# Four parts of 28, 28, 27 and 21 steps in a graph layer's scatter, and a load moved to ScalarE's queue

## The diff under test

The parts get 28, 28, 27 and 21 steps. The last part's sections are loaded and added up in four blocks, with a fifth for 22 tiles. In the last part, which adds up the third, five tiles come to a step instead of four (`fast_items`); the other parts keep their order, and the steps from 25 on have no tile to add. A section's first 448 rows, not 416, are left uncleared in parts 0 and 1, and the clear of the last part's sixth blocks is left out. The load of `rel` (the numbers that `pick` is made of) for the next step is issued by ScalarE after `msg_copy`, where SyncE issued it between its loads of tiles and windows.

```diff
-FLOOR = 416
+FLOOR = 448
+STEPS = (28, 28, 27, 21)
+FIRST_STEP = (0, 28, 56, 83, 104)
+CHUNKS = (5, 5, 5, 4)
+EXTRA_FIRST = (0, 25, 51, 76)
+EXTRA_COUNT = (28, 28, 28, 22)
...
+def closes(k, j):
+
+    return j == STEPS[k] - 1
...
+                    for j in range(25, STEPS[0]):
+                        body(0, j, j)
+                elif k == PARTS - 1:
+                    for j in range(1, STEPS[k]):
+                        body(k, j, q0 + j)
...
-                body(k, 25, q0 + 25)
+                    for j in range(25, STEPS[k]):
+                        body(k, j, q0 + j)
...
+            if k == PARTS - 1:
+                return fast_items(s0, j, bt)
...
+        def fast_items(s0, j, bt):
+
+            def number(m):
+                return s0 + m + min(m // 5, EXTRAS) if m >= 0 else s0 - 1
+
+            def extra_number(e):
+                return s0 + 6 * e + 5 if e >= 0 else s0 - 1
+
+            slots = ((0,), (1, 2), (3,), (4,))
+            todo = []
+            for m in (5 * (j - 1) + r for r in slots[bt]):
+                if m < NT:
+                    todo.append(("main", m // 4, m % 4, number(m), number(m - 2) + 1, number(m - 4) + 1))
+            if bt == 3 and j <= EXTRAS:
+                todo.append(("extra", j - 1, 4, extra_number(j - 1), extra_number(j - 2) + 1, extra_number(j - 2) + 1))
+            return todo
...
                     for item in items(k, j, q, bt):
                         load_rows(k, *item)
-                    if not (j == 25 and k == PARTS - 1):
+                    if not (closes(k, j) and k == PARTS - 1):
                         if bt % 2 == 1:
-                            load_run(k if j < 25 else k + 1, q + 1, bt // 2)
-                        else:
-                            load_rel(q + 1, bt // 2)
+                            load_run(k + 1 if closes(k, j) else k, q + 1, bt // 2)
...
+            def load_rel(q, g):
+                act.wait_ge(pick_ready, STEP_RUNS * (q - 1) + g + 1)
+                act.dma_start(rel[:, g, :], kit.rel_dram[bass.ds(q, 1), g, :].rearrange("o e -> (o e)").partition_broadcast(P)
+                              ).then_inc(rel_loaded[g], 16)
...
                     msg_copy(q, bt)
+                    if bt % 2 == 0 and not (k == PARTS - 1 and closes(k, j)):
+                        load_rel(q + 1, bt // 2)
...
-                if k == 1 and j == EXTRAS + 1:
-                    clear_space(act, kit, 1, kit.extra0[3], EXTRA, MAIN * P, P)
...
-        hot = sb(c, "last_hot", [P, RING, MAIN, P])
+        hot = sb(c, "last_hot", [P, RING, LAST_CHUNKS, P])
...
-        order = list(range(NT, NT + EXTRA // 2)) + list(range(NT))
+        order = list(range(NT, NT + PAIRS_LEFT)) + list(range(NT))
...
-                        sp.dma_start(held(i), at[n * STRIDE:n * STRIDE + MAIN * P, :].rearrange("(p r) d -> p (r d)", r=MAIN)
+                        sp.dma_start(held(i), at[n * STRIDE:n * STRIDE + LAST_CHUNKS * P, :].rearrange("(p r) d -> p (r d)", r=LAST_CHUNKS)
...
-                    for m in range(MAIN if n < NT else 2):
+                    for m in range(LAST_CHUNKS if n < NT else 2):
```

More of the change, by code:

```diff
@@ L125, in build_constants @@
     for k in range(PARTS):
-        last = g.memset(kit.limit[:, k, kit.extra0[k]:kit.extra0[k] + EXTRA], float(STRIDE))
+        if CHUNKS[k] < MAIN:
+            g.memset(kit.limit[:, k, 0:EXTRA_FIRST[k]], float(CHUNKS[k] * P))
+        last = g.memset(kit.limit[:, k, EXTRA_FIRST[k]:EXTRA_FIRST[k] + EXTRA_COUNT[k]], float((CHUNKS[k] + 1) * P))
     g.memset(kit.limit[:, PARTS, :], float(FLOOR))
@@ L151, in build @@
     assert Q <= P and OVER < RUN_EDGES and TAIL == 2 and GROUPS == 24 and SG % 2 == 0 and STAIL == 1
-    assert Q == PARTS * 26 and NT == 98
+    assert Q == FIRST_STEP[PARTS] and NT == 98 and EXTRA_FIRST[-1] + EXTRA_COUNT[-1] == NT
     kit = Kit()
@@ L160, in build @@
     kit.KEPT, kit.SLOTS, kit.SG = KEPT, SLOTS, SG
-    kit.PQ = Q // PARTS
     kit.ROWLEN = D + 1
-    kit.extra0 = [round(k * (NT - EXTRA) / (PARTS - 1)) for k in range(PARTS)]
+    kit.extra0 = EXTRA_FIRST
     kit.xn_dram = nc.dram_tensor("xn_rows", [NT * P, D], F32, kind="Internal").ap()
@@ L167, in build @@
     kit.rel_dram = nc.dram_tensor("rel_rows", [Q, STEP_RUNS, RUN_EDGES], BF16, kind="Internal").ap()
-    SPACE = NT * STRIDE + kit.PQ * STEP_RUNS * RUN_EDGES
+    SPACE = NT * STRIDE + max(STEPS) * STEP_RUNS * RUN_EDGES
     kit.space = [nc.dram_tensor(f"space{i}", [SPACE, kit.ROWLEN], F32, kind="Internal").ap() for i in range(2)]
@@ L488, in _ @@
             for k in range(1, PARTS):
-                last = vec.tensor_scalar(past[:, k - 1:k], col[:], float(k * kit.PQ), float(P), ALU.is_ge, ALU.mult)
+                last = vec.tensor_scalar(past[:, k - 1:k], col[:], float(FIRST_STEP[k]), float(P), ALU.is_ge, ALU.mult)
             st.wait(last)
@@ L544, in spread @@
     space, base, ROWLEN = kit.space, kit.base, kit.ROWLEN
-    N, D, Q, PQ, NT = kit.N, kit.D, kit.Q, kit.PQ, kit.NT
+    N, D, Q, NT = kit.N, kit.D, kit.Q, kit.NT
     GROUPS_A_STEP, RUN_GROUPS = kit.BATCHES, CH // BATCH
@@ L568, in spread @@
         extra_rows = sb(c, "extra_rows", [P, 2 * ROWLEN])
-        bad = hot[0:1, :, :, :].rearrange("o b m e -> o (b m e)")[:, 0:(2 * PARTS + 2) * NT].rearrange("o (a h) -> o a h", h=NT)
+        bad = hot[0:1, :, :, :].rearrange("o b m e -> o (b m e)")[:, 0:(PARTS + 4) * NT].rearrange("o (a h) -> o a h", h=NT)
         rank_bank = [ps(f"rank_ps{i}", [P, 2 * D]) for i in range(2)]
@@ L607, in steps @@
             for k in range(PARTS):
-                q0 = k * PQ
+                q0 = FIRST_STEP[k]
                 body(k, 0, q0)
@@ L637, in items @@
                 return []
-            i = q - k * PQ - 1
+            if k == PARTS - 1:
+                return fast_items(s0, j, bt)
+            i = q - FIRST_STEP[k] - 1
             if j <= EXTRAS:
@@ L642, in items @@
                 return [main, ("extra", i, 4, s + 1, s - 3, s - 3)] if bt == 3 else [main]
-            if j < 25 or bt < 2:
+            if j < 25 or j == 25 and bt < 2:
                 s = s0 + 5 * EXTRAS + 4 * (i - EXTRAS) + bt
@@ L647, in items @@
             return []
+        def fast_items(s0, j, bt):
[11 more added lines that the diff above has]
+            return todo
         def items_back(k, j, q, bt, back):
+            if k == PARTS - 1:
+                n = 4 * j + bt - back
+                return items(k, n // 4, q, n % 4) if n >= 4 else []
             if bt >= back:
                 return items(k, j, q, bt - back)
-            before = {1: 0, 2: 1, EXTRAS + 1: EXTRAS, EXTRAS + 2: EXTRAS + 1, 25: EXTRAS + 2}.get(j, 0)
+            before = {1: 0, 2: 1, EXTRAS + 1: EXTRAS, EXTRAS + 2: EXTRAS + 1, 25: EXTRAS + 2, 26: 25, 27: 26}.get(j, 0)
             return items(k, before, q - 1, bt - back + 4) if j > 0 else []
@@ L682, in load_run @@
                     for b in range(2):
-                        sp.wait_ge(kit.h_stored[b], 16 * (q - 1))
+                        sp.wait_ge(kit.h_stored[b], 16 * (min(q - 1, 25 - b) if isinstance(q, int) else q - 1))
                     hold(kit, sp)
-                if isinstance(q, int) and q == PQ and g == 0:
+                if isinstance(q, int) and q == FIRST_STEP[1] and g == 0:
                     sp.wait_ge(kit.h_stored[0], 16 * (NODES - NODES // 2))
@@ L690, in load_run, with first_rel @@
                              kit.h_dram[bass.ds(r0, P), :]).then_inc(window_loaded[g], 16)
-            def load_rel(q, g):
-                wait_if(sp, pick_ready, STEP_RUNS * (q - 1) + g + 1)
-                sp.dma_start(rel[:, g, :], kit.rel_dram[bass.ds(q, 1), g, :].rearrange("o e -> (o e)").partition_broadcast(P)
+            def first_rel(g):
+                sp.dma_start(rel[:, g, :], kit.rel_dram[0:1, g, :].rearrange("o e -> (o e)").partition_broadcast(P)
                              ).then_inc(rel_loaded[g], 16)
@@ L711, in body @@
                     for b in range(GROUPS_A_STEP):
-                        sp.wait_ge(scattered[b], 16 * BATCH * k * PQ)
+                        sp.wait_ge(scattered[b], 16 * BATCH * FIRST_STEP[k])
                 for bt in range(GROUPS_A_STEP):
@@ L735, in _ @@
                 load_run(0, 0, g)
-                load_rel(0, g)
+                first_rel(g)
             steps(sp, body)
@@ L828, in group @@
             def group(k, j, q, bt):
-                last = k == PARTS - 1 and j == 25
+                last = k == PARTS - 1 and closes(k, j)
                 if not (last and bt >= 2):
@@ L879, in _ @@
             st.rebase(extra)
-            vec.memset(bad[:, 0:PARTS, NT - 1:NT], 0.0)
-            vec.tensor_scalar(bad[:, 0:PARTS, 0:NT - 1], counts[:, 0:PARTS, 0:NT - 1], float(FLOOR), None, ALU.is_lt)
-            st.wait(vec.tensor_tensor(bad[:, PARTS:, :], counts[:], kit.limit[:], ALU.is_gt))
+            vec.memset(bad[:, 0:2, NT - 1:NT], 0.0)
```

(35 more changed lines are left out.)

## What the kernel has to compute

```python
x = x + gnn(layernorm(x), W, bias, src, dst, edge_weight)
x = x + ffn(layernorm(x)[None], ...)[0]      # router, best half of the rows, two products

def gnn(x, W, bias, edge_row, edge_col, edge_val):
    h = x @ W
    msgs = h[edge_col] * edge_val[:, None]
    agg = segment_sum(msgs, edge_row, num_segments=12500)
    return agg + bias
```

## Where the time went without the edit

| | |
|---|---|
| time, median of 3 | 2869.19 us (2868.78 to 2871.39) |
| profiled execution, its own time | 2861.24 us |
| its span | 2859.5 us |
| first and last start of the three tag changes that open parts 1 and 3 | 599.9 and 1660.6 us |
| first and last matmul start of the last part's adding up | 2217.7 and 2452.4 us |
| busy share of the span | TensorE 79%, VectorE 68%, GpSimd 66%, ScalarE 42% |
| mean granted TensorE clock | 0.936 of full speed |
| a load of one tile's five blocks | 642.5 KB, 6.3 us to landing |
| a load of `rel` for one run | 256.0 KB |
| a clear of seven tiles' sections by ScalarE's queue | 1574.1 KB, 11.4 us to landing |

### Profiler output for the unedited kernel

The page is one execution under the profiler, slowest core; times in us unless marked ns, Lnnn a source line. Parts: engine busy times, 40 slices in busy tenths (PEclk is TensorE's granted clock), DMA queues, the critical chain, the costliest instruction groups (busy, mean ns, idle before and its releaser), DMA issues. The chain is left out here.

```text
span 2859.5 us, 52031 instructions
## 1 busy us (share of the span) xinstructions
PE 2272.0 (79%) x12659; PEld 1831.5 (64%) x12659; DVE 1930.6 (68%) x4335; ACT 1193.1 (42%) x3509; POOL 1889.0 (66%) x1856
## 2 busy tenths in 40 slices
PE   3776677677988788789888868888884999449997
PEld 2555555456867676667676656767663788339996
DVE  3666666656776676677776666767663899866664
ACT  2666666643444344444444444444442122122221
POOL 0777677776777677777777777777776255452443
PEclk8999899979999999999999999999997999659999
DMA  8899998999988997889898979899984999711232
GB/s 240 256 276 280 279 270 250 262 255 291 312 275 292 286 283 232 269 281 291 279 285 265 278 219 295 279 289 281 277 268 151 332 354 355 274 46 30 45 47 37
DMA packets 313487, 705.24 MB, mean 247 GB/s; under 512 B 45435, under 2 KB 158732, under 8 KB 313082
## 3 DMA queue, kind: packets, MB, share of 16 engines
q1 hardware_dynamic: 172682, 400.23, 47.7%
q0 software_dynamic: 89264, 231.89, 24.8%
q10 hardware_dynamic: 51445, 72.02, 8.7%
HBM read 378.97 MB, written 325.00 MB: 246 GB/s over the span
## 5 line engine op out<-in xcount | busy, mean ns | idle before, releaser
L1055 POOL DMA_INDIRECT space<-msg,put_row x1664 | 1602.2, 963 | 589.6 <-issue 419.0
L925 PE MATMUL agg_ps<-held_rows,hot 128*128 128x256 f32 x2940 | 713.1, 389 | 61.5 <-DVE base L782 61.4
L914 PE MATMUL msg_ps<-window_high,pick 128*128 128x256 f32 x1664 | 505.4, 332 | 196.2 <-ACT msg L982 98.5
L982 ACT ACTIVATE msg<-msg_ps,cur 128x256 f32<-128x256 f32 x1664 | 648.3, 476 | 0.0
L925 PEld LDWEIGHTS agg_ps<-held_rows,hot 128*128 128x128 f32 x2940 | 539.8, 192 | 140.4 <-DVE base L782 59.5
L914 PEld LDWEIGHTS msg_ps<-window_high,pick 128*128 128x128 f32 x1664 | 329.3, 198 | 293.7 <-ACT msg L982 210.5
L958 ACT ACTIVATE before_sum<-rank_ps,share_bias,share_scale 128x98 bf16<-128x98 f32 x412 | 178.3, 433 | 738.7 <-PE rank_ps L900 729.9
L915 PE MATMUL msg_ps<-window_low,pick 128*128 128x256 f32 x1664 | 436.6, 291 | 0.0
L825 DVE SCALAR_TENSOR_TENSOR put_row<-edges,rank 128x4 int32<-128x4 f32 x416 | 67.4, 162 | 463.2 <-DMA space<-msg,put_row 448.2
L915 PEld LDWEIGHTS msg_ps<-window_low,pick 128*128 128x128 f32 x1664 | 332.1, 200 | 5.3
L817 DVE TENSOR_TENSOR found<-rank_ps,home 128x392 f32<-128x392 f32 x416 | 233.3, 561 | 141.6 <-ACT before_sum L958 141.4
(11 more groups left out here) (211 smaller groups left out, 2800.3 us busy)
## 6 DMA issues: line engine op xcount, KB each, us to landing
held_rows<-space SPq DMA_DIRECT2D x360, 642.5 KB, 6.3
rel<-rel_rows SPq DMA_DIRECT2D x208, 256.0 KB
window<-h_rows SPq DMA_DIRECT2D x208, 128.0 KB
space<-msg,put_row POOLq DMA_INDIRECT x1664
space<-zero ACTq DMA_DIRECT2D x14, 1799.0 KB
more_rows<-space SPq DMA_DIRECT2D x32, 642.5 KB, 6.3
space<-zero ACTq DMA_DIRECT2D x11, 1574.1 KB, 11.4
out<-base SPq DMA_DIRECT2D x1, 12416.0 KB
```

The lines of the kernel that those rows point to most:

```text
L914: t_.matmul(msg_ps[half][:, i, :], lhsT=pick[:, g, e0:e0 + P], rhs=high[:, g, :], start=True, stop=False)
L925: last = t_.matmul(agg_ps[ring % 2][:, 0, :], lhsT=hot[:, ring % 2, m, :], rhs=data[:, m, 0:D], start=(m == 0), stop=(m == MAIN - 1))
L982: last = act.activation(msg[:, bt, kk, 0:D], msg_ps[half][:, i, :], ACT.Copy, scale=cur[:, g, WGT, k0 + kk:k0 + kk + 1])
L1055: pool.indirect_dma_start(out=space[k % 2], out_offset=bass.IndirectOffsetOnAxis(ap=put_row[:, bt, kk:kk + 1], axis=0), in_=msg[:, bt, kk, ...
```

## Measured

New time over old: 1.0479, so slower.

| | before | after |
|---|---|---|
| time, median | 2868.99 us (2867.78 to 2871.39) | 3005.79 us (3002.93 to 3011.83) |
| span of the profiled execution | 2859.5 us | 3003.3 us |
| mean granted TensorE clock | 0.936 | 0.909 |

The ratio is 1.0479, 95% interval 1.046 to 1.0497: slower by 137 us, outside the range of the prediction. The profiled execution of the kernel before was 8 us faster than its median, so the two spans differ by a little more, 143.8 us. Where the time went can be read from the start times of GpSimd's scatters in the two traces. A step is 16 of them; undisturbed it takes 20.2 to 20.3 us.

The account below looks back on a forecast made before the run. It took TensorE to bound the finish and GpSimd's scatters the spread, at 20.25 us a step. Its terms, -30 + 20 - 2 = -12 us, gave 2857 us, range 2828 to 2882; faster 0.54, same 0.18, slower 0.28.

Parts of the forecast that it names:

- adding up the last part: Finish after the spread: fewer matmuls and smaller hot matrices, VectorE at about 1.86 us a tile; 30 us gained.
- the last part's fuller steps: Last part's steps, five tiles for four: TensorE 19.9 of 20.25 us, DMA about 1.0; 1 us a step, 20 us lost.
- smaller clears: Clears in part 0: being smaller, they give 2 us.
- change of queue: Loads of the pick's numbers change queue on engines that GpSimd does not wait for: nothing gained or lost.
- The sentence on the other side: Fuller steps: TensorE's chain waits on top of full DMA queues, 2.2 us more each, 44 us lost, about 2881 us.

Follow-up runs that it names:

- the kernel with equal parts: The kernel before with only the loads of the pick's numbers moved to ScalarE's queue, parts left equal; 2930.76 us, ratio 1.0221.

## Afterwards

### Why the prediction was wrong

The prediction was 2857 us, 12 us faster; the change took 3005.79 us against 2868.99, a ratio of 1.0479 (1.046 to 1.0497). Its sum had three terms: 30 us gained in adding up the last part, 20 us lost in the last part's fuller steps and 2 us gained by smaller clears. It put the change of queue at nothing.

**Main cause.** In the last part's steps, which now add up five tiles each, VectorE and TensorE wait for each other by turns: steps (16 scatters each) of mostly 26.9 us in place of 20.25, 126 us in all. With only VectorE's order changed there, so that it adds finished tiles at the start of a group, the steps were back at 20.25 us and the time at 2887.21 us, ratio 1.0069 (1.0051 to 1.0087). The new order puts two tiles into the second of four groups. With two accumulators, the later of the two needs the sum of the tile two before it; VectorE comes to that sum only behind a hot matrix, which needs the earlier of the two from TensorE, and behind the pick and a reduction. In one step of the trace TensorE waited 3.48 and 2.35 us for such sums and VectorE 3.80 us for the matmuls between; over 17 steps TensorE's waits came to 99.2 us, 5.8 us a step, where it had been 0.8 us before the change; with the order turned 1.0 us was left in 380 us.

**The step that failed: the fuller step was sized by work.** The prediction took TensorE's busy time (17.7 us a step), added ten instructions (2.2 us), found 19.9 under 20.25 us and allowed 1 us for full DMA engines. The work was sized well: with the waits gone TensorE was busy 19.4 us a step, at 315 GB/s and a DMA share of 0.97, and the step did not grow at all. What was left out is which instruction waits for which. The sentence on the other side named waits in TensorE's chain on top of full DMA queues, but at 2.2 us a step and 2881 us; the step grew by 6.6 us, with the DMA engines at 0.75. That the amount of work was not the cause shows in a run that left the fifth block of each of those tiles out: as many matmuls and bytes a step as before, and yet steps of 27.3 us.

**The waits also cost clock.** In part 3 the granted clock fell from 1.00 to 0.93 (1900 to 2200 us), and TensorE was busy 21.1 us a step; with the same tiles and the order turned it was busy 19.4 us at 1.00. With 5.8 us of waits the 21.1 make the 26.9. In one step ten matmuls behind the 3.48 us wait took 4.08 us at a granted clock of 0.58, and ten behind the 2.35 us wait took 2.40 us at 1.00. The Trainium skill, "TensorE: Matmul & The Clock Gate", section "HAM oscillation — how this bites in real kernels", tells of bursts of matmuls, between waits for DMAs, that each start at the lower clock. This trace agrees behind the first of the two waits (4.08 us) and not behind the second (2.40 us).

**The second step that failed: the queue was given nothing.** The prediction held that the loads of the pick's numbers move between engines that GpSimd does not wait for. The rows it read already had GpSimd wait for ScalarE's messages (18.6 us of idle time) and VectorE's `put_row` (9.4 us), and ScalarE's queue also carries the clears of the two spaces. Behind one of 3598 KB, the issue of a 256 KB load took 16.25 us in place of 0.34 and held ScalarE, which copies the messages that GpSimd scatters, for 15.23 us; the load then landed late, and VectorE's pick waited 14.74 us for it. GpSimd stood 7.06 us for the messages and 11.94 us behind the pick: a step of 41.5 us. In parts 0 and 1 the late loads and held issues cost 43 us. With these loads asked for by SyncE again and all else as in the changed kernel, the two parts lost what they had lost before the change (21.5 us) and the time was 2962.0 us, ratio 1.0329; the kernel before with nothing but the loads moved took 2930.76 us, ratio 1.0221; with nothing but the large clear of part 1 cut into 14 pieces the 41.5 us step was gone and the time 2982.3 us. The Trainium skill, "DMA: Bandwidth & Descriptors", section "Two DMAs through the same engine are not ordered", says that within one queue of a DMA engine descriptors start in order; the pick's waits for these loads, 44.8 us against 0.5 before, agree.

**What held.** Adding up the last part gained 27 us from last scatter to last matmul (252.3 to 225.2), where 30 had been said, and for the reason given: the matmul instructions of that adding up fell from 1036 to 828, and VectorE became the limit, busy 98.75 of 100 us. With VectorE's order turned and the loads asked for by SyncE, the kernel took 2829.13 us against 2863.07 beside it, ratio 0.9884 (0.9867 to 0.9901). The 2 us for smaller clears rested on no row and cannot be told apart: two runs with the same code in parts 0 and 1 lost 21.5 and 13 us there.

### What to carry to other kernels

Before a ring of two buffers is loaded more densely, write down for each user in program order which release it waits for and what stands ahead of that release on its engine; busy times alone cannot show that two engines with room to spare will wait by turns. Put what frees a buffer first in a group, and what takes one later. Before a small load moves to another engine's queue, look at the largest transfer in that queue: an engine whose instructions feed the bottleneck should not have to issue behind megabytes.

### What the runs showed of the hardware

- Issuing a DMA is not always a fixed cost: for a 256 KB load it took 0.34 us at the median, 16.25 us behind a clear of 3598 KB in the same queue, and 20.8 us behind such a clear in the kernel with equal parts. In the 16.25 us, ScalarE finished the three copies ahead of the load and then stood for 15.23 us. The Trainium skill, "DMA: Bandwidth & Descriptors", section "Issuing engines are not separate DMA queues", calls the time to initiate a DMA usually small beside the DMA itself; here the median agrees (0.34 us, where a 642.5 KB load takes 6.3 us to landing) and the issue behind the clear does not (16.25 of the 38 us until the pick could start).
- Taking work from TensorE did not shorten its steps while the waits stayed: with a fifth of the tiles' matmuls left out the granted clock fell from 0.93 to 0.81, the steps were 27.3 us in place of 26.9, and eight matmuls took 3.75 us behind a 3.35 us wait, 1.96 us without one.
- The DMA engines at a share of 0.97 and 315 GB/s did not slow the scatters: 20.25 us a step, as at 0.90 and 284 GB/s.
